# The front half of a two-layer kernel, run as two loops over tiles instead of six stages

## The diff under test

The stages become two loops over turns. The first does layer 0's spectra and its attention together: the spectrum of tile i, the cumulative sum of tile i-2, the transposes of i-3, the output projection of i-4. Routing of layer 0 is worked out at its end. The second loop has 22 turns: turn i does expert chunk i (for the first 16), and, once a sequence's four chunks are through (turns 5, 9, 13 and 17), its gated sum, statistics and normalisation; from turn 7 on each turn also takes one tile (turn 18 two) through layer 1's transposes, projections, products and cumulative sum. The sigmoid comes from ScalarE's own table in place of exp, add, ln, exp. Banks for layer 1's attention are single where they were double. Layer 1's choices, and the one-hot tables for the gathers, move behind the first shared sequence. The large matrices, the routed experts and the end of the kernel stay.

```diff
-def spare(n):
-
-    return n >= ALONE and n % 2 == 1
+def entering(i):
+
+    tiles = []
+    if 0 <= i - 7 < NT - TPS:
+        tiles.append(i - 7)
+    if NT - TPS <= i - 6 < NT:
+        tiles.append(i - 6)
+    return tiles
+
+
+def leaving(i):
+
+    b, c = divmod(i - 5, C0)
+    return b if c == 0 and 0 <= b < NSEQ else None
...
+            def add(b):
+
                 seq = slice(b * TPS, (b + 1) * TPS)
-                pool.wait_ge(s_silu0, b + 1)
+                pool.wait_ge(s_y0_set, (b + 1) * 2 + free["y0_set"])
                 g.tensor_tensor(ffn[:, seq, :], ffn[:, seq, :], s[:, seq, :], ALU.mult).then_inc(s_pool_link, 1)
                 pool.wait_ge(s_pool_link, link.next())
                 g.tensor_tensor(x[:, seq, :], x[:, seq, :], ffn[:, seq, :], ALU.add).then_inc(s_added, 1)
 
-
...
+            def rows(t):
+
+                b = t // TPS
+                if b > 1 and t % TPS == 0:
+                    pool.wait_ge(s_rows_stored[b % 2], 16)
+                pool.wait_ge(s_xn_ready, NT + t + 1)
+                g.tensor_copy(xsp[:, t % (2 * TPS), 0, :], xn[:, t, :]).then_inc(s_rows_hi, 1)
+                pool.wait_ge(s_rows_hi, t + 1)
+                g.tensor_tensor(xsp[:, t % (2 * TPS), 1, :], xn[:, t, :], xsp[:, t % (2 * TPS), 0, :],
                                 ALU.subtract).then_inc(s_rows_lo, 1)
...
-            prefix(0, 1)
+            for i in range(TURNS):
+                for t in entering(i):
+                    rows(t)
+                    if t % TPS in (1, 2):
+                        prefix(t, 1)
+                if leaving(i) is not None and leaving(i) < NSEQ - 1:
+                    add(leaving(i))
 
...
+            for i in range(NT + 4):
+                if i < NT:
+                    spectrum(i)
+                if 2 <= i < NT + 2:
+                    cumulate(i - 2, 0)
+                if 3 <= i < NT + 3:
+                    turn(i - 3)
+                if 4 <= i:
+                    project(i - 4)
...
+            def turn_normalised(t):
+
+                pe.wait_ge(s_xT_lo, NT + t + free["xT_lo"])
+                transpose_xn(t, 1, bank[3])
+
+            def project1(t):
+
+                pe.wait_ge(s_xT_lo, NT + t + 1 + free["xT_lo"])
+                for w in range(2):
+                    if w == 0:
+                        pe.wait_ge(s_kvprod, t)
+                    else:
+                        pe.wait_ge(s_qg_made, t + free["qg_made"])
+                    dst = bank[w][:, :]
+                    cs = slice(w * 2 * D, (w + 1) * 2 * D)
+                    mm(dst, ones2[:, :], ab2[:, cs], start=True, stop=False)
+                    for k in range(KC):
+                        last = split_mm(dst, tok(t, k, xTh), tok(t, k, xTl), wa1[:, 0, k, cs], wa1[:, 1, k, cs],
+                                        False, k == KC - 1)
+                    last.then_inc(s_kvq_ready, 1)
+
...
+            for i in range(TURNS):
+                for t in entering(i):
+                    turn_normalised(t)
+                if i < CHUNKS:
+                    if i == 0:
+                        pe.wait_ge(s_spectra, NT + free["spectra"])
+                    up(i)
+                if i == 0:
                     turn_gates()
+                if 1 <= i <= CHUNKS:
+                    gate_up(i - 1)
+                if leaving(i) is not None:
+                    down(leaving(i), 0)
+                if i == 7:
+                    pe.wait_ge(s_z_made, NT + free["z_made"])
+                    pe.wait_ge(s_wa_split, 1)
+                    pe.wait_ge(s_ab_set, 32)
+                    pe.wait_ge(s_zT_copied, NT + free["zT_copied"])
+                if i == CHUNKS + 2:
+                    pe.wait_ge(s_hg_ready, CHUNKS + free["hg_ready"])
+                    pe.wait_ge(s_xT_lo, NT + NT - TPS - 1 + free["xT_lo"])
+                    router(1, 6, 0, NT - TPS - 1)
+                for t in entering(i):
+                    project1(t)
+                    if t > 0:
+                        cumulate(t - 1, 1)
+                if leaving(i) is not None:
+                    down(leaving(i), 1)
+            cumulate(NT - 1, 1)
+            router(1, 6, NT - TPS - 1, NT).then_inc(s_logits_ready, 1)
+
             def first_layer(n0, rhs_h, rhs_l, cols, e, w1, between=None):
 
                 for u in range(UNITS):
...
+            def ffn_gate(b, h):
+
+                act.wait_ge(s_y0_ready, b * 2 + (h + 1) + free["y0_ready"])
+                t = b * TPS + 2 * h
+                fn(ffn[:, t:t + 2, :], bank[7][:, :].rearrange("p (t d) -> p t d", t=2),
+                   ACT.Sigmoid).then_inc(s_gate0, 1)
+
+            def gates(t):
+                j = t % TPS
+                act.wait_ge(s_kvq_ready, 2 * t + 1)
+                if t > 1:
+                    act.wait_ge(s_kvprod, t - 1)
+                copy(kcp[j % 2], bank[0][:, 0:D]).then_inc(s_k_copied, 1)
+                act.wait_ge(s_kvq_ready, 2 * t + 2)
+                act.wait_ge(s_qg_made, t - 1 + free["qg_made"])
+                fn(sig[j % 2], bank[1][:, D:2 * D], ACT.Sigmoid, scale=1.0 / WS).then_inc(s_sig_ready, 1)
+
+            tables("sigmoid_and_others")
+            act.wait_ge(s_gate_diff, 1)
...
+            for i in range(TURNS):
+                for t in entering(i):
+                    high(1, t, bank[3][:, 0:D])
+                if i < CHUNKS:
+                    round_and_gate(i)
+                if i == 0:
                     for b in range(NSEQ):
                         act.wait_ge(s_gT_ready, b + 1)
                         copy(g3T[:, b * SEQ:(b + 1) * SEQ], bank[6 + b % 2][0:3 * E, :]).then_inc(s_gT_set, 1)
+                if i == 5:
                     act.wait_ge(s_wu_set, 1)
+                    act.wait_ge(s_prep, 3)
+                if leaving(i) is not None:
+                    ffn_gate(leaving(i), 0)
+                for t in entering(i):
+                    gates(t)
+                if leaving(i) is not None:
+                    ffn_gate(leaving(i), 1)
+                b = leaving(i - 1) if leaving(i) != NSEQ - 1 else NSEQ - 1
+                if b is not None and (b < NSEQ - 1 or i == CHUNKS + 1):
+                    tables("sqrt_and_others")
+                    deviations(2 + b, b * TPS, (b + 1) * TPS)
+                    tables("sigmoid_and_others")
+                if i == CHUNKS + 3:
+                    act.wait_ge(s_rows_lo, HT)
+                    act.wait_ge(s_stA_in, 32)
+                    copy(w1p[1][:, 0, :, :].rearrange("p k f -> p (k f)"), stA[:, :], scale=WS).then_inc(s_w1_hi, 1)
+            act.wait_ge(s_rows_lo, NT)
+            act.wait_ge(s_xT_ready, 2 * NT)
+            act.wait_ge(s_stB_in, 16)
+            copy(w2p[1][:, 0, :, :].rearrange("p k f -> p (k f)"), stB[:, :], scale=WS).then_inc(s_w2_hi, 1)
 
             def split_high(n, q):
...
+            def gated_out(b, h):
+
+                dve.wait_ge(s_gate0, b * 2 + h + 1)
+                t = b * TPS + 2 * h
+                v.tensor_tensor(ffn[:, t:t + 2, :], bank[7][:, :].rearrange("p (t d) -> p t d", t=2),
+                                ffn[:, t:t + 2, :], ALU.mult).then_inc(s_y0_set, 1)
+
+            def add_last(h):
+
+                t = NT - TPS + 2 * h
+                dve.wait_ge(s_s_set, t + 2 + free["s_set"])
+                dve.wait_ge(s_y0_set, 2 * (NSEQ - 1) + h + 1 + free["y0_set"])
+                v.tensor_tensor(ffn[:, t:t + 2, :], ffn[:, t:t + 2, :], s[:, t:t + 2, :], ALU.mult).then_inc(s_dve_link, 1)
+                dve.wait_ge(s_dve_link, link.next())
+                v.tensor_tensor(x[:, t:t + 2, :], x[:, t:t + 2, :], ffn[:, t:t + 2, :], ALU.add).then_inc(s_dve_link, 1)
+                dve.wait_ge(s_dve_link, link.next())
+                statistics(t, t + 2)
+
+            def keyed(t):
+
+                dve.wait_ge(s_k_copied, t + 1)
+                v.scalar_tensor_tensor(kvn[:, t, :], bank[0][:, D:2 * D], 1.0 / (WS * WS), kcp[t % 2],
+                                       ALU.mult, ALU.mult).then_inc(s_kvprod, 1)
+                dve.wait_ge(s_sig_ready, t + 1)
+                v.scalar_tensor_tensor(qg[t % TPS], bank[1][:, 0:D], 1.0 / WS, sig[t % 2],
+                                       ALU.mult, ALU.mult).then_inc(s_qg_made, 1)
+
+            def attended(t):
+
+                dve.wait_ge(s_cum_ready, t + (NT + 1) + free["cum_ready"])
+                dve.wait_ge(s_qg_made, t + 1 + free["qg_made"])
+                v.tensor_tensor(s[:, t, :], bank[2][:, 0:D], qg[t % TPS],
+                                ALU.mult).then_inc(s_cum_used, 1)
+
...
+            for i in range(NT + 2):
                 if i < NT:
+                    sums_of_squares(i)
+                if 2 <= i:
+                    products(i - 2)
+                if 1 <= i <= NT:
+                    spectrum(i - 1)
+                if i == 2:
 
                     dve.wait_ge(s_wu_hi, 1)
```

(147 more changed lines are left out.)

452 lines of the change are left out of this document (133 added, 319 removed).

## The program it belongs to

```python
# layer 0
xn = layernorm(x)
q, kv = fft_l2normalised(xn @ W_q.T), fft_l2normalised(xn @ W_kv.T)   # 16 heads of 16
s = ifft(q * cumsum(kv, axis=1)).real @ W_o.T
top, sel = top_k(xn @ router_w.T, 2)                  # 8 experts of width 64
g = silu(sum over sel of softmax(top) * ((silu(xb @ w1) * (xb @ w3)) @ w2))   # xb: bfloat16
x = x + s * g
# layer 1
xn = layernorm(x)
q, k, v = (xn @ W.T + b for each)
s = q * cumsum(k * v, axis=1) * sigmoid(xn @ Wg.T + bg)
p, i = top_k(softmax(xn @ gate_w), 2)                 # 8 experts, hidden 1024, capacity 320 per choice
g = silu(routed_experts(xn, p, i) + 0.2 * shared_expert(xn))
return x + s * g
```

## Where the time went without the edit

| what | us |
|---|---|
| median of three timed executions | 618.03 |
| the profiled execution | 616.35 |
| its span | 614.5 |
| TensorE busy | 526.6 (86%) |
| VectorE busy | 376.3 (61%) |
| ScalarE busy | 327.6 (53%) |
| GpSimd busy | 201.1 (33%) |

### One profiled run, no edit

How to read it: one execution, slowest core, us unless ns; L and a number is a source line. 1 busy time by engine, 2 the same in 40 slices (tenths; PEclk the granted TensorE clock), 3 DMA queues, 4 the chain that set the end, 5 groups by cost and what they waited for, 6 DMA issues and landing times.

```text
span 614.5 us, 10748 instructions
## 1 busy us (share of the span) xinstructions
PE 526.6 (86%) x3708; PEld 356.5 (58%) x3708; DVE 376.3 (61%) x793; ACT 327.6 (53%) x633; POOL 201.1 (33%) x204
## 2 busy tenths in 40 slices
PE   1787478886327999999999999999999999999992
PEld 1542254552223444447577687878787878787762
DVE  4769968776897232455454574746565665655456
ACT  2444557785722221352645566665757484839290
POOL 3030044239354050000500326263535344141615
PEclk9989789996555999999999999999999999999997
DMA  8900000003022000300350216263535444251254
GB/s 257 309 5 0 0 2 0 1 16 122 1 68 69 1 1 0 137 1 2 103 189 2 77 62 163 70 155 88 135 104 118 132 90 146 35 162 19 33 149 137
DMA packets 38167, 48.52 MB, mean 79 GB/s; under 512 B 5783, under 2 KB 33687, under 8 KB 38099
## 3 DMA queue, kind: packets, MB, share of 16 engines
q1 hardware_dynamic: 29380, 37.26, 18.8%
q0 software_dynamic: 7920, 10.74, 9.6%
q10 hardware_dynamic: 832, 0.08, 0.1%
HBM read 37.06 MB, written 12.19 MB: 80 GB/s over the span
## 4 chain that ended last, share of the span: by engine, by line
PE 53%; DVE 22%; ACT 12%; issue 9%; DMA 1%; POOL 1%; ACTq 0%; SPq 0%; DVEq 0%; POOLq 0%
PE bank L658 15%; PE bank L659 14%; PE bank L660 14%; ACT hh L1159 4%; ACT big L985 3%; DVE early L1293 2%; DVE big L1303 2%; DVE big L1222 2%; PE bank L859 2%; ACT work L1158 2%; DVE early L1361 2%; DVE stt L1201 1%; DVE xTl L1228 1%; DVE early L1347 1%; PE bank L696 1%
## 5 line engine op out<-in xcount | busy, mean ns | idle before, releaser
L1158 ACT ACTIVATE work<-bank,b 128x320 f32<-128x320 f32 (+1 forms) x160 | 92.9, 581 | 126.8 <-PE bank L660 122.9
L1508 DVE TENSOR_TENSOR hl<-work,hh 128x320 f16<-128x320 f32 (+1 forms) x160 | 85.3, 533 | 68.5 <-ACT hh L1159 68.5
L658 PE MATMUL bank<-big,hh 128*128 128x256 f16 x448 | 122.2, 273 | 0.9 <-DVE big L1534 0.3
L660 PE MATMUL bank<-big,hl 128*128 128x256 f16 x448 | 122.1, 272 | 0.0
L659 PE MATMUL bank<-big,hh 128*128 128x256 f16 x448 | 122.0, 272 | 0.0
L629 POOL DMA_INDIRECT acc_rows<-ybuf,row x40 | 68.2, 1706 | 133.8 <-DVE ybuf L1587 128.7
L1159 ACT ACTIVATE hh<-bank,b 128x320 f16<-128x320 f32 (+1 forms) x160 | 92.9, 581 | 0.0
L658 PE MATMUL bank<-early,big 128*128 128x320 f16 x256 | 76.5, 299 | 0.7 <-DVE early L1524 0.7
L660 PE MATMUL bank<-early,big 128*128 128x320 f16 x256 | 76.5, 299 | 0.0
L659 PE MATMUL bank<-early,big 128*128 128x320 f16 x256 | 76.5, 299 | 0.0
L618 POOL DMA_INDIRECT early<-xs_rows,idx x40 | 38.6, 965 | 80.8 <-DMA acc_rows<-big 35.9
(11 more groups left out here) (225 smaller groups left out, 1130.4 us busy)
## 6 DMA issues: line engine op xcount, KB each, us to landing
stA<-in_w SPq DMA_DIRECT2D x8, 1024.0 KB, 5.0
stB<-in_w SPq DMA_DIRECT2D x8, 1024.0 KB, 6.7
x<-in_x SPq DMA_DIRECT2D x4, 512.0 KB, 7.1
stB<-in_sw SPq DMA_DIRECT2D x2, 1024.0 KB, 5.9
stA<-in_sw SPq DMA_DIRECT2D x2, 1024.0 KB, 7.1
xs_rows<-early SPq DMA_DIRECT2D x4, 512.0 KB, 2.9
big<-acc_rows SPq DMA_DIRECT2D x4, 512.0 KB, 5.7
acc_rows<-big SPq DMA_DIRECT2D x3, 512.0 KB, 2.9
```

The source lines that it names most:

```text
L658: mm(dst, lh, rh, start=start, stop=False)
L660: return mm(dst, ll, rh, start=False, stop=stop)
L1158: fn(hf[u % 3][:, 0:cols], src[:, 0:cols], ACT.Gelu, bias=bias, scale=1.0 / WS)
L1508: ins = v.tensor_tensor(hl[:, u, col0:col0 + cols], hf[u % 3][:, 0:cols], hh[:, u, col0:col0 + cols], ALU.subtract)
```

## Expected

TensorE was to bound both loops, though not everywhere: 157 us of work plus exposed waits and routing gave 208 us against 227; less 2 us given back, a gain of about 17 us: 601 us. Predicted 600 us, between 584 and 616.

## Timing with the edit

The edit cost 2.7% of the run time.

The changed kernel takes 633.22 us (median of 8 runs, 632.04 to 634.32). The kernel before, run beside it, takes 616.4 us. The ratio is 1.0266, 95% interval 1.0247 to 1.0285: slower by 16.8 us.

The account below looks back on a forecast made before the run.

Parts of the forecast that it names:

- TensorE has 157 us of work at full clock: From 39.7 us to the shared expert: 173.6 us of TensorE busy time, less slow-clock time in normalisation and expert loop, leaves 157 us.
- 43 us of waits in the same stretch: Added to 157 us: 6 first loop, 7 gates, 12 first seven turns, 9 first normalised tile, 3 at each of three handoffs.
- the way the time could end on the other side: Single banks make every turn a TensorE, ScalarE, VectorE, TensorE round trip: 2 us wait in each of 16 turns, about 622 us.
- First normalised tile 9 us: Exposed wait until the first normalised tile: gated sum on GpSimd (2463 + 2363 ns), then statistics, square root, scale; 9 us.
- handoffs 3 us each: Exposed wait of 3 us at each of three further sequence handoffs, after the first normalised tile.
- Layer 1's routing in front of the shared expert costs 8 us: Layer 1's routing, now standing in front of the shared expert, adds 8 us to the sum.
- choices among the shared sequences 2 us: Layer 1's choices, put among the shared sequences, give back 2 us of the gain.
- The overlap of attention and experts is what gains: Layer 1's attention, filling TensorE alone (67.24 of 68.00 us), runs beside experts and normalisation, where TensorE was left waiting.

## Looking back

### Why the forecast was wrong

The forecast was 600 us, with slower by over 2% at 6 in 100; measured were 633.22 us against 616.4 us for the kernel before (ratio 1.0266, interval 1.0247 to 1.0285).

**The main cause is TensorE's clock, brought onto the path by the waits of the two new loops.** The changed kernel runs its front half as two loops over turns (first layer 0's attention, then the experts with layer 1's attention from turn 7 on). With matmuls whose results nobody reads put into the loops' waits, and the order of all other work kept, the changed kernel took 619.27 us (ratio to the kernel before 1.0046, interval 1.0027 to 1.0065) at a granted clock of 0.985 instead of 0.935: some 13.5 of the 16.8 us. Such filling in the kernel before brought nothing (615.42 us, ratio 0.999, interval 0.9973 to 1.0007), though its clock rose too, from 0.938 to 0.974; by an estimate from the granted clock in slices of 2 us it removed about 7 of 18 us of TensorE's extra time there, against 23 of 26 us in the changed kernel, and what the other 11 us cost is open. Both kernels have about the same mean clock, so the mean said nothing. What counts is whose time is slow: in the kernel before, the slow matmuls come where VectorE sets the pace (busy 30.30 of 35.00 us of normalisation, TensorE busy 18.23 us at a clock of 0.50). In the changed kernel, of the 14.8 us between the two traced executions, 9.9 us came back in turns 7 to 21, in which TensorE is the busiest engine (74.06 and 29.55 us against VectorE's 61.10 and 10.17), and 4.0 us in turns 0 to 6, in which it is not (21.08 us against 24.45) but waits and is waited for in turn.

The TensorE page of the Trainium skill ("TensorE: Matmul & The Clock Gate", section "HAM oscillation — how this bites in real kernels") describes this for long waits: they let the clock fall, and the work behind each starts slow. The trace agrees for the longest: after the 9.06 us wait for the first normalised tile a 512-column matmul followed the last by 0.43 us, and from 153 us on by 0.22 us. Behind the 3.43 us wait it differs: the first matmuls ran at full clock, and the slow ones came from 183.8 to 187.0 us, over a microsecond later. The page prices slow time at one half of it. Here that estimate of the loss was too high: 24 us by the traces, 13.5 us when the waits were filled. The rows (start us, length us):

```profile
149.32 0.63 PE L668 MATMUL bank<-wa,xTh 128*128 128x512 f16 x1
149.75 0.63 PE L669 MATMUL bank<-wa,xTl 128*128 128x512 f16 x1
...
153.18 0.38 PE L667 MATMUL bank<-wa,xTh 128*128 128x512 f16 x1
153.39 0.38 PE L668 MATMUL bank<-wa,xTh 128*128 128x512 f16 x1
...
182.56 0.59 PE L799 MATMUL bank<-ybuf,hl 128*128 128x512 bf16 x2
183.00 0.59 PE L803 MATMUL bank<-ybuf,hl 128*128 128x512 bf16 x2
...
184.78 0.63 PE L668 MATMUL bank<-wa,xTh 128*128 128x512 f16 x1
185.20 0.63 PE L669 MATMUL bank<-wa,xTl 128*128 128x512 f16 x1
```

**The second cause is the order inside a turn.** VectorE normalised the next tile as the last instruction of a turn, behind the products that wait for TensorE's last matmuls, and the next turn began with that tile's transposes. TensorE stood still 0.93 to 1.83 us in nine turns, 12.4 us in sum, ahead of tiles whose statistics had long been ready. (Only a sequence's first tile has to wait for its handoff: the gated sum, statistics and square root behind the sequence's last expert chunk.) With the normalisation issued earlier, and nothing else, the kernel took 627.31 us (ratio 1.0171, interval 1.0121 to 1.0221), about 6 us less. A part of the rest was taken back: in the traced execution two handoff waits grew from 3.43 and 3.72 us to 5.14 and 5.13 us, and the clock of turns 7 to 17 fell from 0.90 to 0.84. Two of the four executions, at a whole-run clock of 0.934, took 625.2 and 625.5 us; the other two, at 0.926, took 629.1 and 630.4 us. With both edits the kernel took 614.05 us (ratio 0.9975, interval 0.9956 to 0.9994): the two causes together are as large as the whole loss against the kernel before.

Point by point, what the forecast said. It summed to 208 us from 39.7 us to the shared expert, and 241.6 us were measured; of the 33.6 us missing, 22 are TensorE's busy time and 12 are waits.

- *TensorE has 157 us of work at full clock between 39.7 us and the shared expert.* Right as an amount: it was busy 178.9 us there after the change (54.24 + 21.08 + 74.06 + 29.55), and about 24 us of that is the surcharge of stretches at half clock (half of the busy time in them, read in slices of 4 us). Wrong as a term of the sum, which needs the time as it will run: I took the slow clock off, as if denser loops ran at full speed, though I had just listed their waits. This is the step that failed. The term was 22 us too small (157 against 178.9), and filling the waits gave 13.5 us back.
- *43 us of waits in the same stretch (51 with the routing behind it).* TensorE stood still for 241.6 - 178.9 = 62.7 us. The nine turn waits (12.4 us) were not in the sum. I named them as the way the time could end on the other side, at 2 us in each of 16 turns and 622 us in all. By its own terms that sum is 601 + 32 = 633 us; that this is the time measured is luck, since the waits were 12.4 us and not 32. The mechanism named, single PSUM banks, was wrong too: the view of waits shows TensorE waiting for none in these turns. A wait of 4.29 us in turn 20 was missed as well; there ScalarE and VectorE split the shared expert's weights (1.91 and 2.29 us) ahead of the copies for the tile's projections.
- *First normalised tile 9 us, handoffs 3 us each.* Close: 9.06 us, then 3.43, 3.72 and 5.01 us.
- *Layer 1's routing in front of the shared expert costs 8 us, choices among the shared sequences 2 us.* The second was close: the part from just ahead of the shared expert to the end took 350.1 us instead of 347.5, 2.6 us more. The first was too high as far as TensorE's own work goes: the router's matmuls for the first eleven tiles ran from 245.46 to 247.34 us, and the other five tiles' came behind 281.3 us.
- *The overlap of attention and experts is what gains.* Its sign was right: with the attention tiles moved behind the expert turns, in the same code, the kernel took 649.06 us (ratio 1.0537, interval 1.0501 to 1.0573), 16 to 17 us more, where the forecast's overlap would have been worth 25. But a tile by itself now takes 5.1 to 5.5 us where the old stage took 4.25; its transposes and their copy through ScalarE and VectorE stand in its own turn (TensorE waited 24.0 us in 16 tiles for that copy). A part of what the overlap hides is thus work that the change itself exposed.

What stays open: even with both causes removed the kernel is 14 us above the forecast. Turns 18 to 21 with the router still take 35.2 us, the handoffs still wait, and the stages that the new loops replaced may not have been as empty as their busy shares looked; no run separates these.

### What to carry to other kernels

Count TensorE's busy time at the clock it will have, not at full clock: a rearrangement that trades waits on another engine's path for waits on TensorE's own can lose more by the clock than by the waits themselves (13.5 us against some 6 here). To find what the clock costs, fill the waits with matmuls that nobody reads, in the kernel before too: where that brings nothing, the slow time it removed was off the path. Check how much it did remove. In a software pipeline of in-order engines, put what the next turn starts with ahead of what waits for this turn's last result.

### What the runs showed of the hardware

A VectorE product of two bfloat16 tiles of 128x512 in SBUF took 0.42 us, and 2.45 us while GpSimd's gated sum ran. The timelines of the changed kernel, VectorE first, then GpSimd:

```profile
173.42 0.42 DVE L1337 TENSOR_TENSOR early<-early 128x512 bf16<-128x512 bf16 x1
173.88 2.45 DVE L1339 TENSOR_TENSOR early<-early 128x512 bf16<-128x512 bf16 x1
```

```profile
173.64 2.40 POOL L579 TENSOR_TENSOR x<-x,big 128x1024 f32<-128x1024 f32 x1
```

The product, started 0.24 us after the second of the sum's two instructions, ends 0.29 us behind it. The Trainium skill ("SBUF — State Buffer", section "SBUF: two separate sides") calls the pair of ports an exclusive lock for the whole instruction of the one that comes first; these two rows agree. The same happened at all three handoffs whose sum runs on GpSimd (2.19 and 2.44 us at the first, 2.45 us at each of the others). What it cost them is less than its length. At the first the statistics began at 142.59 us, 0.9 us behind the end of the sum that they need anyway; at the second VectorE stood idle for 1.09 us behind the product, waiting for ScalarE. No run takes it away, so its price is not measured.
